# Causal self-attention with fp32 32-row tiles kept on chip, maxima taken for two heads at a time

## What was changed

Nothing leaves the chip: projections give q and k with each head in 32 partitions of its own (16 features, then a row for the maxima in q and -1 in k), by weights whose columns are spread by GpSimd. Scores of both passes are fp32 matmuls on the 16 or 17 rows of one head. The work is cut in eight blocks (a group of four heads and half of the queries). The first pass fills two PSUM banks with two heads, and one instruction of VectorE takes the maxima of both; for diagonal tiles a bf16 matmul writes the mask ahead of the scores. One transpose a block brings the maxima onto the rows of q. The second pass fills and exponentiates one bank, one head, at a time. Sums of weights are spread over 32 rows each by a matmul, inverted for a whole block of 512 columns, and multiplied on, and the output is used as it lies, with x and its bias added by TensorE. `AHEAD` says for each item of the second pass how many items of the first go ahead of it. The layer norm runs in groups of two tiles.

```diff
-def causal_attention(sh, name, dv, scale, v_load, out_tok, staged, sent):
...
-def write_parts(sh, name, tasks, scratch, weights, hT, start):
...
+SLOT = 32
+BLOCKS = [(0, 0), (0, 1), (1, 0), (1, 1), (2, 0), (2, 1), (3, 1), (3, 0)]
+def first_pass():
+    turn_after, rows_after = 2, 3
+    items = []
+    for b, (i, qc) in enumerate(BLOCKS):
+        scores = [("score", b, t, kc, hp) for t in range(4 * qc, 4 * qc + 4) for kc in range(qc + 1) for hp in range(G // 2)]
+        late = [("turn", b - 1)] * (b > 0) + [("share", b - 1 - rows_after)] * (b > rows_after)
+        items += scores[:turn_after] + late + scores[turn_after:]
+    return items + [("turn", len(BLOCKS) - 1)] + [("share", b) for b in range(4, 7)]
+def second_pass():
+    def projects(i):
+        return [("project", i, c, side) for c in range(2) for side in range(2)]
+    def values(half):
+        return [("values", 2 * half + j) for j in range(2)]
+    items = projects(0) + values(0) + projects(1) + values(1)
+    for b, (i, qc) in enumerate(BLOCKS):
+        if b in (1, 2):
+            items += projects(b + 1)
+        items += [("exp", b, kt, h) for kt in range(4 * qc + 4) for h in range(G)]
+    return items
...
+AHEAD = (0, 0, 0, 1, 2, 3, 4, 5, 6, 7, 8, 9, 13, 14, 14, 15, 15, 16, 17, 18, 18, 19, 19, 20, 20, 20, 21, 21, 21, 22, 23, 24, 30,
...
+def self_attention(sh):
+    ins, ps = sh.ins, sh.psum
+    qT, kT = (sh.take("p (i s) -> p i s", NG * S, i=NG) for _ in range(2))
+    v = sh.take("p (t h n) -> p t h n", BT * HEADS * SLOT, t=BT, h=HEADS)
...
+    RX = 12
...
+    def banks_a(n):
+        at = A0 + 2 * (n % RA)
+        return ps[:, at:at + 2, :]
+    def bank_a(n):
+        return banks_a(n)[:, 0, :]
+    def bank_b(n):
+        return ps[:, B0 + n % RB, :]
...
+    A0, RA, B0, RB, ACC = 0, 2, 4, 3, 7
...
+            for c in range(DC):
+                src = w_all[:, k, c, :].rearrange("p (h d) -> p h d", d=DH)
+                dst = w_qk[:, k, c].rearrange("p i (h n) -> p (i h) n", h=G)
+                for half in range(2):
+                    eng.tensor_copy(dst[:, :, half * DH:(half + 1) * DH], src).then_inc(s["spread_qk"], 1)
...
+        def scale(b):
+            i, qc = BLOCKS[b]
+            eng.wait_ge(s["emptied"], FIRST.index(("share", b)) + 1)
+            eng.tensor_tensor(oT[:, i, cols(qc)], oT[:, i, cols(qc)], rc[:, b % 2, :], ALU.mult).then_inc(s["scaled"], 1)
+        for e in CUT:
+            b = SECOND[EXPS[e]][1]
+            if e == min(n for n in CUT if SECOND[EXPS[n]][1] == b) and b >= 3:
+                scale(b - 3)
+            eng.wait_ge(s["exped"], e + 1)
+            corner = ex[:, e % RX - 1:e % RX + 1, 0:P]
+            eng.affine_select(out=corner, in_=corner, compare_op=ALU.is_ge, fill=0.0, base=0,
+                              pattern=[[0, 2], [1, P]], channel_multiplier=-1).then_inc(s["masked"], 1)
...
+        def keep_out(b):
+            i, qc = BLOCKS[b]
+            eng.wait_ge(s["av_done"], LAST[b] + 1)
+            eng.activation(oT[:, i, cols(qc)], ps[:, ACC, :], ACT.Copy).then_inc(s["kept_out"], 1)
+        e = 0
+        for n, item in enumerate(SECOND):
+            eng.wait_ge(s["second"], n + 1)
+            src = bank_b(n)
+            if item[0] == "project":
+                _, i, c, side = item
+                if side == 0:
+                    eng.activation(qT[:, i, cols(c)], src, ACT.Identity, scale=own_row).then_inc(s["copied"], 1)
+                else:
+                    eng.activation(kT[:, i, cols(c)], src, ACT.Identity, scale=own_row, bias=minus).then_inc(s["copied"], 1)
+            elif item[0] == "values":
+                for j in range(2):
+                    half = src[:, j * D:(j + 1) * D]
+                    eng.activation(v[:, 2 * item[1] + j, :, 0:DH], half.rearrange("p (h d) -> p h d", d=DH), ACT.Copy)\
+                        .then_inc(s["copied"], 1)
+            else:
+                _, b, kt, h = item
+                w = span(BLOCKS[b][1], kt)[1]
+                if e >= RX:
+                    eng.wait_ge(s["av_done"], e - RX + 1)
+                eng.activation(ex[:, e % RX, 0:w], src[:, 0:w], ACT.Exp, scale=DH ** -0.5).then_inc(s["exped"], 1)
+                if e - LAG in LAST:
+                    keep_out(LAST.index(e - LAG))
+                e += 1
...
+        for n, item in enumerate(FIRST):
+            if item[0] == "score":
+                _, b, t, kc, hp = item
+                r, w = b % 2, min((t + 1) * P - kc * BANK, BANK)
+                eng.wait_ge(s["filled"], n + 1)
+                eng.tensor_reduce(mx[:, r, kc, t % 4, 2 * hp:2 * hp + 2], banks_a(n)[:, :, 0:w], AX_X, ALU.max).then_inc(s["emptied"], 1)
+                if (t, kc, hp) == (4 * BLOCKS[b][1] + 3, BLOCKS[b][1], G // 2 - 1):
+                    eng.wait_ge(s["emptied"], n + 1)
+                    if b >= 2:
+                        eng.wait_ge(s["filled"], at_turn(b - 2) + 1)
+                    eng.tensor_tensor(tops[:, r, :, :, DH], mx[:, r, 0], mx[:, r, kc], ALU.max).then_inc(s["topped"], 1)
+            elif item[0] == "turn":
+                i, qc = BLOCKS[item[1]]
+                eng.wait_ge(s["filled"], n + 1)
+                eng.scalar_tensor_tensor(qT[:, i, cols(qc)], bank_a(n), sum_row, qT[:, i, cols(qc)], ALU.mult, ALU.add)\
+                    .then_inc(s["emptied"], 1)
+            else:
+                b = item[1]
+                eng.wait_ge(s["filled"], n + 1)
+                if b >= 2:
+                    eng.wait_ge(s["scaled"], b - 1)
+                eng.reciprocal(rc[:, b % 2, :], bank_a(n)).then_inc(s["emptied"], 1)
...
+        b = len(BLOCKS) - 1
+        i, qc = BLOCKS[b]
+        eng.wait_ge(s["shared"], 1)
+        eng.wait_ge(s["scaled"], b - 1)
+        eng.reciprocal(rc[:, b % 2, :], ps[:, ACC, :]).then_inc(s["inverted"], 1)
+        eng.wait_ge(s["inverted"], 1)
+        eng.tensor_tensor(oT[:, i, cols(qc)], oT[:, i, cols(qc)], rc[:, b % 2, :], ALU.mult).then_inc(s["inverted"], 1)
...
+        def project(n, i, c, side):
+            eng.wait_ge(s["spread_qk"], 4 * DC)
+            eng.wait_ge(s["hT_made"], 2 * DC * (c + 1))
             for k in range(DC):
-            for k in range(DC):
+                mm = eng.matmul(bank_b(n), w_qk[:, side, k, i, :], hT[:, k, cols(c)], start=k == 0, stop=k == DC - 1)
+            mm.then_inc(s["second"], 1)
...
+        def head(h):
+            return slice(SLOT * h, SLOT * h + DH)
+        def bars(n):
+            _, b, t, kc, hp = FIRST[n]
+            w = min((t + 1) * P - kc * BANK, BANK)
+            wait_emptied_a(n)
+            if kc == t // 4:
+                for k in range(2):
+                    eng.matmul(banks_a(n)[:, k, w - P:w], sh.ident_bf, sh.masks.mask_q, start=True, stop=True)
+        def score(n):
+            _, b, t, kc, hp = FIRST[n]
+            i, qc = BLOCKS[b]
+            w = min((t + 1) * P - kc * BANK, BANK)
+            if (t, kc, hp) == (4 * qc, 0, 0):
+                wait_projected(eng, i, qc)
+            diagonal = kc == t // 4
+            for k in range(2):
+                rows = head(2 * hp + k)
+                mm = eng.matmul(banks_a(n)[:, k, 0:w], qT[rows, i, t * P:(t + 1) * P], kT[rows, i, kc * BANK:kc * BANK + w],
+                                start=not diagonal, stop=True, skip_group_check=diagonal)
+            mm.then_inc(s["filled"], 1)
+        def turn(n, b):
+            eng.wait_ge(s["topped"], b + 1)
+            wait_emptied_a(n)
+            for t in range(4):
+                mm = eng.transpose(bank_a(n)[:, t * P:(t + 1) * P], tops[:, b % 2, t].rearrange("p h n -> p (h n)"), sh.ident)
+            mm.then_inc(s["filled"], 1)
+        def shares(dst, b):
+            i, qc = BLOCKS[b]
+            eng.wait_ge(s["share_made"], 1)
+            eng.wait_ge(s["kept_out"], b + 1)
+            return eng.matmul(dst, spread.rearrange("p h n -> p (h n)"), oT[:, i, cols(qc)], start=True, stop=True)
...
+        def second(n, e, b, kt, h):
+            i, qc = BLOCKS[b]
+            first, w = span(qc, kt)
+            if (kt, h) == (0, 0):
+                eng.wait_ge(s["emptied"], at_turn(b) + 1)
+            rows = slice(SLOT * h, SLOT * h + DH + 1)
+            eng.matmul(bank_b(n)[:, 0:w], kT[rows, i, kt * P:(kt + 1) * P], qT[rows, i, qc * BANK + first:(qc + 1) * BANK],
+                       start=True, stop=True).then_inc(s["second"], 1)
+        def products(e):
+            _, b, kt, h = SECOND[EXPS[e]]
+            i, qc = BLOCKS[b]
+            first, w = span(qc, kt)
+            if e in CUT:
+                eng.wait_ge(s["masked"], CUT.index(e) + 1)
+            else:
+                eng.wait_ge(s["exped"], e + 1)
+            if kt == 0:
+                eng.wait_ge(s["copied"], copies_to(SECOND.index(("values", 2 * qc + 1)) + 1))
+                eng.wait_ge(s["v_ones"], 1)
+                if b:
+                    eng.wait_ge(s["kept_out"], b)
+            for h in range(G):
```

(257 more changed lines are left out.)

272 lines of the change are left out of this document (19 added, 253 removed), and 7 rows, old and new, of the table AHEAD.

## The computation

```python
def attention(x, wq, wk, wv, wo, bo):
    b, t, _ = x.shape
    q = (x @ wq).reshape(b, t, HEADS, HEAD_DIM)
    k = (x @ wk).reshape(b, t, HEADS, HEAD_DIM)
    v = (x @ wv).reshape(b, t, HEADS, HEAD_DIM)
    scores = jnp.einsum('bqhd,bkhd->bhqk', q, k)
    mask = jnp.arange(t)[:, None] < jnp.arange(t)[None, :]
    scores = jnp.where(mask, -jnp.inf, scores)
    attn = jax.nn.softmax(scores / np.sqrt(HEAD_DIM), axis=-1)
    ctx = jnp.einsum('bhqk,bkhd->bqhd', attn, v).reshape(b, t, EMB)
    return ctx @ wo + bo
...
h = layernorm(x, ln1_scale, ln1_shift)
x = x + attention(h, wq, wk, wv, wo, bo)
h = layernorm(x, ln2_scale, ln2_shift)
x = x + moe_ff(h, gate_w, w1, w2, w3)
```

## The kernel as it stood

| | us |
|---|---|
| runs of the kernel before | 1900.85, 1907.59, 1948.85 (median 1907.59) |
| profiled execution, its own time | 1901.87 |
| its span on the slowest core (core 1) | 1900.1 |
| self-attention phase, first and last instruction | 1128.7 to 1405.0 |
| in 1128.5 to 1402.0: PE, DVE, ACT, POOL busy | 211.5, 133.8, 99.8, 47.8 |
| granted TensorE clock there | 0.78 |

### Its profile

One profiled execution on the slowest core, in us unless ns is written; L12 is line 12 of the kernel. 1 busy time (PEld: TensorE's weight loads), 2 busy tenths in 40 slices (PEclk: granted clock), 3 DMA queues, 4 the chain that ended last, 5 costly groups with the idle time before them and its releaser, 6 DMA issues. The chain is left out here.

```text
span 1900.1 us, 18299 instructions; the slowest of 8 cores (1875.5 to 1900.1 us)
## 1 busy us (share of the span) xinstructions
PE 1369.2 (72%) x5638; PEld 686.6 (36%) x5638; DVE 1288.8 (68%) x1933; ACT 904.9 (48%) x1651; POOL 951.9 (50%) x607
## 2 busy tenths in 40 slices
PE   7386667767676686766549837588876993789768
PEld 3032223222222232212122314233245993346557
DVE  1599999999999999999985444566222113656432
ACT  3576666766667666665544332244621221213220
POOL 0598879898898988989741042011203223300000
PEclk9597777978778787877669658688857897789779
DMA  2938375474645648365300015630018992570000
GB/s 54 202 77 189 72 131 122 98 171 89 142 93 113 147 84 177 78 145 125 72 23 1 1 44 120 58 40 7 1 45 281 296 297 61 163 189 1 26 0 7
DMA packets 105338, 191.99 MB, mean 101 GB/s; under 512 B 39988, under 2 KB 61060, under 8 KB 101912
## 3 DMA queue, kind: packets, MB, share of 16 engines
q1 hardware_dynamic: 100056, 149.52, 36.3%
q0 software_dynamic: 5184, 41.29, 7.1%
HBM read 161.82 MB, written 27.79 MB: 100 GB/s over the span
## 5 line engine op out<-in xcount | busy, mean ns | idle before, releaser
L670 POOL TENSOR_TENSOR arena<-arena 128x1024 f32<-128x1024 f32 x256 | 596.7, 2358 | 30.7 <-DVE psum L934 20.8
L934 DVE TENSOR_TENSOR_SCAN psum<-psum,arena 128x512 f32<-128x512 f32 x384 | 474.2, 1248 | 32.0 <-ACT psum L823 24.9
L823 ACT ACTIVATE psum<-arena 128x512 f32<-128x512 f32 x512 | 346.3, 689 | 146.8 <-DVE arena L899 135.9
L1035 PE MATMUL psum<-arena 128*32 128x512 f32 x1024 | 173.2, 762 | 197.0 <-DVE arena L899 120.0
L899 DVE TENSOR_TENSOR arena<-psum,arena 128x512 f32<-128x512 f32 x384 | 259.0, 675 | 0.0
L934 DVE TENSOR_TENSOR_SCAN arena<-psum,arena 128x512 f32<-128x512 f32 x128 | 159.4, 1246 | 15.3 <-POOL arena L670 6.7
L645 POOL TENSOR_TENSOR arena<-arena 128x1024 f32<-128x1024 f32 x64 | 150.5, 2351 | 30.6 <-DVE arena L934 26.0
L973 PE MATMUL psum<-arena 128*128 128x512 f32 x256 | 138.3, 691 | 4.1 <-DVE arena L908 3.1
L1035 PEld LDWEIGHTS psum<-arena 128*32 128x32 f32 x1024 | 23.4, 120 | 311.4 <-DVE arena L899 212.0
L1367 DVE TENSOR_REDUCE arena<-psum 128x1 f32<-128x512 f32 (+3 forms) x192 | 97.0, 553 | 50.0 <-PE psum L1430 40.9
L986 PE MATMUL psum<-arena 128*128 128x512 f32 x256 | 113.7, 597 | 8.6 <-ACT arena L721 8.6
(11 more groups left out here) (395 smaller groups left out, 2288.4 us busy)
## 6 DMA issues: line engine op xcount, KB each, us to landing
arena<-mb_dt_rows SPq DMA_DIRECT2D x124, 512.0 KB, 10.0
mb_dt_rows<-arena SPq DMA_DIRECT2D x32, 512.0 KB, 11.8
arena<-mb_bc_rows SPq DMA_DIRECT2D x28, 512.0 KB, 10.7
arena<-f_parts SPq DMA_DIRECT2D x48, 128.0 KB, 7.4
arena<-L_ffn_w SPq DMA_DIRECT2D x10, 512.0 KB, 10.0
arena<-L_attn_in_proj_w SPq DMA_DIRECT2D x8, 512.0 KB, 13.6
f_parts<-arena SPq DMA_DIRECT2D x12, 256.0 KB, 5.3
arena<-l_k_parts SPq DMA_DIRECT2D x24, 128.0 KB, 4.8
```

Of the source, the lines that this page charges most:

```text
L670: eng.tensor_tensor(drive[:, v % RD], dt_units[:, i % 2, j:j + 2, 1, :], bc_units[:, g % 2, 0, q:q + 1, :].to_broadcast([P, 2, BANK]), ALU ...
L823: eng.activation(state(u), dt_units[:, i % 2, j, 0, :], ACT.Exp, scale=a_neg[:, g // BLOCK % 2, p:p + 1]).then_inc(decay_ready, 1)
L934: eng.tensor_tensor_scan(hidden(u), state(u), drive[:, u // 2 % RD, u % 2, :], first, ALU.mult, ALU.add).then_inc(scanned, 1)
L1035: mm = eng.matmul(ps[32 * k:32 * k + 32, Y + m % 2, :], sums, hc[:, (u - j + k) % RW, :], start=False, stop=q == NP - 1)
```

## On the chip

The kernel now needs 8.4% more time.

The kernel after takes 2063.7 us (2060.5 to 2067.8) against 1909.4: 1.084 times as long, 95% interval 1.079 to 1.089. The forecast was 1856 us, range 1828 to 1908.

| | stage, median of 8 cores (lowest to highest) | rest of the program after it |
|---|---|---|
| before | 265.9 us (262.5 to 277.2) | 490 to 500 us |
| after | 428.0 us (421.3 to 431.3) | 497 to 508 us |

A forecast was written before the change was run, and what follows sets the result against it. TensorE was taken to bound the self-attention stage: some 200 us of work at a clock of 0.87 plus about 28 us uncovered, 226 us for the stage, 50 saved, hence 1856 us, range 1828 to 1908.

The forecast's parts named there:

- TensorE's clock in the stage: Self-attention stage: TensorE granted a clock of 0.87, so its work there takes some 200 us.
- the amount of work: TensorE in the self-attention stage: scores 100 us, products 31, projections 27, bars, turns and sums 22, plus unpriced tiling switches.
- overlap 2.5 deep: Both fp32 score passes in self-attention: matmuls overlap some 2.5 deep, taking 100 us instead of 247 serial.
- row tiles overlap: Self-attention scores: 32-row tiles in different banks overlap as four 32-column tiles do, whose eight instructions run in 1.06 us.
- 28 us that TensorE's work does not cover: Lead and end of the self-attention stage: about 28 us added to TensorE's some 200 us.
- switching between tilings: TensorE in the self-attention stage: switching between tilings listed as added work, with no size given.
- the first score: Start of the self-attention stage: first scores near 20 us into the stage instead of 48.
- the end fell: End of the self-attention stage: about 12 us instead of 31, with transposes and per-tile output matmuls removed.
- maxima in pairs: VectorE in self-attention: 96 maxima of double width take 87 us, where 192 single ones took 102.
- reciprocals: VectorE in self-attention: eight added reciprocals over 512 elements, 3.35 us each, seven of them in the steady part.
- exponentials: ScalarE in self-attention: exponentials on single banks at 592 ns rise from 77 to 94 us.
- The way to the other side: Self-attention scores: row tiles don't overlap, TensorE needs 350 us at full clock, kernel about 2000 us; slower given 0.15.

## Afterwards

### Why the prediction was wrong

**The main cause: matmuls on 16 and 17 rows were granted little more than half the clock, 0.55.** The forecast took TensorE's clock in the stage to be 0.87, as it was in the kernel before in 1240 to 1280 us, where scores use 96 or 99 rows. In the kernel after it was 0.55 in the middle of the stage, although TensorE was busy 349 of 361 us. It had been 0.88 in the first 43 us, where projections on all 128 rows fill most of the time, and fell to 0.52 in the 31 us behind them, where 16- and 17-row scores took over: the lower of the two levels, 1.2 instead of 2.4 GHz, nearly all the time. The kernel before on core 1, then the kernel after on core 3 (us, busy us of PE, PEld, DVE, ACT and POOL, granted clock, DMA share, GB/s):

```profile
1240.00:1280.00 40.00, 34.02 (x225) 12.60 (x217) 24.46 (x54) 18.66 (x26) 6.51 (x16) 0.87 0.40 48
```

```profile
1169.00:1200.00 31.00, 30.43 (x111) 12.69 (x111) 10.00 (x11) 7.12 (x17) 3.25 (x8) 0.52 0.00 1
```

With only this changed, that each score matmul takes 32 rows of which the added ones are zeros, the clock was 0.85 to 0.96, the stage fell from 428.0 to 309.5 us and the kernel from 2064 to 1949. That is 118 of the 162 us by which the stage had grown (265.9 to 428.0 us). With each score matmul on all 128 rows, the keys zero outside their head's rows, the clock was 1.00, and the stage 388.2 us although no two scores overlapped any more.

The Trainium skill, "TensorE: Matmul & The Clock Gate", Part 1, says that "the default state is throttled, and activity releases the throttle", and its section "Why this matters for your kernels" advises to keep TensorE busy continuously. Here the trace does not bear that advice out as it stands: 97% busy at 0.55 with 16 and 17 rows, 94% busy at 0.93 with 32, 98% busy at 1.00 with 128.

**The second step that failed: the amount of work.** The forecast took both score passes to overlap 2.5 deep and so to fill 100 us at full clock instead of 247, and all of TensorE's work to be 180 there. (At its clock of 0.87 these are 207 us and not the 198 that it used, a slip of 9.) The step that row tiles overlap was right: two fp32 matmuls of 512 columns ran in 1.13 us, and took 1.88 on full rows. Its size was not. Busy time times clock, as an estimate of the work at full clock, gives for the middle of the stage 349 x 0.55 = 192 us with 16 and 17 rows, 224 x 0.93 = 208 with 32, and 313 (busy 312 to 314 of 318 to 319 us, at 1.00) with full rows and no overlap; so the overlap saves 105 to 121 of the 247 us, a depth of 1.7 to 2.0, and not 2.5. The lead-in adds 38 x 0.88 = 33 us and the end some 20, which makes 245 to 261 in all; the matmuls with wo at the end had been left out of the sum. At the forecast's own clock of 0.87 this is 282 to 300 us, and with its 28 us that TensorE's work does not cover 310 to 328: the stage would have been longer than before even without the fall of the clock, and with 32 rows it was, 300 to 325 us over the cores.

**What broke the overlap** was in part the mask: 64 diagonal tiles of the first pass begin with bf16 matmuls on the whole array that write the mask. With these taken out the stage was 42 us shorter at the clock of 0.54, and 20 us shorter where 32 rows kept the clock at 0.91. The forecast had named "switching between tilings" and given it no price. The Trainium skill, "TensorEngine Tiling (Array Packing)", Key Properties, says that a change of tiling mode drains TensorE; the run agrees, since about 30 of the 42 us are beyond the 12 us in which mask matmuls run alone. Also without them second-pass scores ran for 79 of 319 us with nothing beside them (103 of 361 with them). How much of that goes back to the products, whose column tiles are another change of tiling, or to issuing the second pass one head at a time was not tried.

**What remains with 32 rows**, 309.5 against 265.9 us, is mostly the price of fp32 scores: two instructions and 0.86 us for 512 columns, where in the kernel before four bf16 matmuls of 512 columns ran in 1.04 us:

```profile
1356.59 1.04 PE L1495 MATMUL psum<-arena 99*128 99x512 bf16 x4
```

With q and k in bf16, one instruction a score, the stage was 265.4 us with 16 and 17 rows and 260.5 with 32 (this one on another chip). The clock was 0.65 and 0.67 in these, so that much less work on TensorE was not returned in full.

**What was right**: the first score came 15 us into the stage (20 forecast, 48 before) and the second pass began after 43 us instead of 85; the end fell from 32 to 16 us (12 forecast); maxima in pairs took 91.7 us in all (87 forecast, 102 before); reciprocals 3.36 us each; exponentials 89 us (94 forecast). None of this sets the time once TensorE is busy 97%. The way to the other side was named as "row tiles don't overlap", at 2000 us, with 0.15 for slower: the direction and nearly the time, but by another mechanism, since row tiles did overlap. That its time comes near is luck: its 350 us of work at the forecast's clock of 0.87 are 402, which gives 2034 us or more and not 2000. With full rows, where scores really do not overlap, the kernel took 2018 us at a clock of 1.00.

### What to carry to other kernels

A matmul on few rows takes as long as one on 128 (here one fp32 matmul of 512 columns took 2.07 us on 17 rows at the lower clock, and two took 1.88 us on 128 rows at the full one), and here it also cost the clock: before q and k are cut into 16-row heads, price TensorE by the granted clock of matmuls with that many rows, not by that of the kernel before. Where a tile has 32 rows anyway, let the matmul take them all, zeros included; that edit of two lines was worth 115 us of 2064 with fp32 scores; with bf16 scores it brought the stage from 265.4 to 260.5 us, no clear gain. And count the changes of tiling between row tiles that ought to overlap, a mask matmul on the whole array among them.

### What the runs showed of the hardware

Adding rows of zeros to otherwise the same matmuls, fp32 scores on 16 and 17 rows, raised the granted clock from 0.55 to 0.93. The clock did not follow the rows alone: the same 32-row tiles with one bf16 pass a score instead of fp32's two instructions were granted 0.67 (TensorE busy 164 of 191 us). Why that is, whether the type, the shorter bursts or the pauses between them, was not tried and stays open. A TensorE that is busy is not one at full clock: it was busy 97% of 361 us at 0.55 and 98% of 186 us at 1.00.
